# Early sigmoids between the last gate tiles, magnitudes and one quantisation by ScalarE

## The edit

The eight early sigmoids, behind the last row of x, are interleaved with the last six gate tiles' copies. Their magnitudes are taken apart from them: five at the start of step 9, one at the start of step 10, two at the end; they get a buffer of their own. In the second block the magnitudes of the second third of the gate go from VectorE (two instructions) to ScalarE (eight, in the first four own steps). VectorE's gate scaling no longer stands behind the wait for the up copies. The own rows' sigmoid quantisation and product stand ahead of VectorE's last reduction, and the quantisation of that product goes from VectorE (two instructions) to ScalarE (one).

```diff
--- before.py
+++ after.py
@@ -84,6 +84,7 @@
         TILE_STEPS = -(-TILES // TILES_PER_STEP)
         PEAK_STEP = FIRST_TILE_STEP + TILE_STEPS
         GATE_STEPS = (PEAK_STEP, PEAK_STEP + 1, PEAK_STEP + 2)
+        EARLY_MAGNITUDES = (range(0, 5), range(5, 6), range(6, NCH))
         TOKEN_PARTS = 4
         SIDE_BANKS = 2
         half_step = -(-PLAIN_PER_STEP // 2)
@@ -163,7 +164,7 @@
         h_first = sb("h_first", [P, OWN])
         h_split = sb("h_split", [P, 2, OWN], F32R)
         diag = [[sb(f"x_diag{i}", [P, G, OWN, K], F32R) for i in range(2)], [sb("h_diag", [P, G, OWN, K], F32R)]]
-        grid_part = [shared["x_grid_part"], sb("h_grid_part", [P, OWN, P])]
+        grid_part = [sb("x_grid_part", [P, OWN, P]), sb("h_grid_part", [P, OWN, P])]
         keep = sb("keep", [P, OWN // 2, P])
         links = [shared["x_links"][:, :].rearrange("p (n a) -> p n a", a=CHAIN), sb("h_links", [P, OWN, CHAIN])]
         sums = [sb("x_sums", [P, OWN]), sb("h_sums", [P, OWN])]
@@ -599,8 +600,12 @@
                     if slot == 5:
                         bias_tokens()
                 elif t in GATE_STEPS:
-                    for n in gates_in_slot(t, slot):
-                        gate_tile(n)
+                    if slot == 0 and GATE_STEPS.index(t):
+                        for n in EARLY_MAGNITUDES[GATE_STEPS.index(t) - 1]:
+                            early_magnitude(n)
+                    if t < EXACT - 1:
+                        for n in gates_in_slot(t, slot):
+                            gate_tile(n)
                 else:
                     for i in in_slot(slot, step_tiles(t)):
                         tile(t, i)
@@ -613,7 +618,10 @@
                 nc.scalar.activation(shared["sig"][0][:, s], gate[:, s], ACT.Sigmoid, scale=scale[:, GATE:GATE + 1]) \
                     .then_inc(early_sigmoids, 1)
 
-                act.wait_ge(prefix_ready[X], PARTS * EXACT)
+            def early_magnitude(n):
+
+                act.wait_ge(gate_copied, n + 1)
+                s = slice(n * CH, (n + 1) * CH)
                 nc.scalar.activation(shared["gate_abs"][:, s], gate[:, s], ACT.Abs).then_inc(early_magnitudes, 1)
 
             act.wait_ge(units_set, 2)
@@ -668,8 +676,14 @@
                         make_x_odd(t + 1, HALVES.index(half))
                 for slot in range(slot + 1, SLOTS_PER_STEP):
                     side_work(t, slot)
-            for n in range(NCH):
-                early_sigmoid(n)
+                if t == EXACT - 1:
+                    late_gates = [n for slot in range(SLOTS_PER_STEP) for n in gates_in_slot(t, slot)]
+                    for n in range(NCH):
+                        early_sigmoid(n)
+                        if n < len(late_gates):
+                            gate_tile(late_gates[n])
+                    for n in EARLY_MAGNITUDES[2]:
+                        early_magnitude(n)
 
         @block.vector
         def _(dve):
@@ -998,6 +1012,7 @@
     OWN_STEPS = T - EXACT
     TILES = M * NCH
     SIGMOID_STEPS = (M - 1) * NCH // 2
+    MAGNITUDE_STEPS = NCH // 2
     with ExitStack() as ctx:
         def sb(name, shape, dt=F32):
             return ctx.enter_context(nc.sbuf_tensor(name, shape, dt))
@@ -1031,10 +1046,11 @@
         own_z, own_state = sem("own_z"), sem("own_state")
         up_y, up_copied = sem("up_y"), sem("up_copied")
         own_y, own_y_copied = sem("own_y"), sem("own_y_copied")
-        sig_ready = sem("sig_ready")
+        sig_ready, magnitude_ready = sem("sig_ready"), sem("magnitude_ready")
         own_tokens_ready = sem("own_tokens_ready")
         own_integers = {k: sem(f"own_{k}_integers") for k in ("gate", "up")}
         own_sig, own_o = sem("own_sig"), sem("own_o")
+        own_products, own_gs_integers = sem("own_gs_products"), sem("own_gs_integers")
         down_ready, summed, stored = sem("down_ready"), sem("summed"), sem("stored")
         v_op = sem("v_op")
 
@@ -1119,6 +1135,10 @@
                 nc.scalar.activation(sig[m][:, s], gate[:, m, s], ACT.Sigmoid, scale=scale[:, GATE:GATE + 1]) \
                     .then_inc(sig_ready, 1)
 
+            def magnitude(n):
+                m, s = chunk(n)
+                nc.scalar.activation(gate_abs[m][:, s], gate[:, m, s], ACT.Abs).then_inc(magnitude_ready, 1)
+
             def upper(n):
                 m, s = chunk(n)
                 act.wait_ge(up_y, n + 1)
@@ -1143,6 +1163,9 @@
                 if i < SIGMOID_STEPS:
                     sigmoid(NCH + 2 * i)
                     sigmoid(NCH + 2 * i + 1)
+                    if i < MAGNITUDE_STEPS:
+                        magnitude(NCH + 2 * i)
+                        magnitude(NCH + 2 * i + 1)
                 else:
                     upper(i - SIGMOID_STEPS)
             for n in range(OWN_STEPS - SIGMOID_STEPS, TILES):
@@ -1152,6 +1175,9 @@
             nc.scalar.activation(flat(own["sig"][:, :, :]), own_int["gate"], ACT.Sigmoid,
                                  scale=scale[:, GATE:GATE + 1]).then_inc(own_sig, 1)
             own_values("up", UP)
+            act.wait_ge(own_products, 1)
+            nc.scalar.activation(own_int["gate"], flat(own["gate"][:, :, :]), ACT.Copy, scale=inv[:, GS:GS + 1]) \
+                .then_inc(own_gs_integers, 1)
 
         @block.gpsimd
         def _(pool):
@@ -1208,14 +1234,15 @@
 
                 if m:
                     dve.wait_ge(sig_ready, m * NCH)
+                if m == 1:
+                    dve.wait_ge(magnitude_ready, NCH)
                 op(v.tensor_scalar(sig_int[:, m, :], sig[m], 65536.0, 65535.0, ALU.mult, ALU.min))
                 loose(v.tensor_tensor_reduce(out=sig[m], in0=gate_abs[m], in1=sig_int[:, m, :],
                                              op0=ALU.mult, op1=ALU.max, scale=1.0, scalar=0.0,
                                              accum_out=gs_amax[:, m:m + 1]))
 
             gate_sig(0)
-            for m in range(1, M):
-                magnitudes(m)
+            magnitudes(M - 1)
             for m in range(1, M):
                 gate_sig(m)
             settle()
@@ -1224,28 +1251,31 @@
             dve.wait_ge(peak_shared, 1)
             scales(col(GS), real=factor[:, col(GS)])
 
+            def own_gate_sig():
+
+                dve.wait_ge(own_sig, 1)
+                op(v.tensor_scalar(own_int["sig"], own_values["sig"], 65536.0, 65535.0, ALU.mult, ALU.min))
+                dve.wait_ge(own_integers["gate"], 1)
+                v.tensor_tensor(own_values["gate"], own_int["gate"], own_int["sig"], ALU.mult).then_inc(own_products, 1)
+
             def gs_up(m):
 
+                op(v.tensor_scalar(gs_int[:, m, :], sig[m], inv[:, col(GS)], None, ALU.mult))
+                if m == M - 1:
+                    own_gate_sig()
                 dve.wait_ge(up_copied, (m + 1) * NCH)
-                op(v.tensor_scalar(gs_int[:, m, :], sig[m], inv[:, col(GS)], None, ALU.mult))
                 loose(v.tensor_tensor_reduce(out=sig[m], in0=up_abs[:, m, :], in1=gs_int[:, m, :], op0=ALU.mult,
                                              op1=ALU.max, scale=1.0, scalar=0.0, accum_out=o_amax[:, m:m + 1]))
 
             gs_up(0)
             dve.wait_ge(own_state, OWN_STEPS)
             quantise_own(own_tokens, HS).then_inc(own_tokens_ready, 1)
-            for m in range(1, M):
-                gs_up(m)
+            gs_up(1)
+            gs_up(M - 1)
             settle()
             v.tensor_reduce(peak[:, col(O)], o_amax[:, :], AX.X, ALU.max).then_inc(peak_ready, 1)
 
-            dve.wait_ge(own_sig, 1)
-            op(v.tensor_scalar(own_int["sig"], own_values["sig"], 65536.0, 65535.0, ALU.mult, ALU.min))
-            dve.wait_ge(own_integers["gate"], 1)
-            op(v.tensor_tensor(own_values["gate"], own_int["gate"], own_int["sig"], ALU.mult))
-
-            op(v.tensor_scalar(own_values["gate"], own_values["gate"], inv[:, col(GS)], -QMAX - 1.0, ALU.mult, ALU.max))
-            op(v.tensor_scalar(own_int["gate"], own_values["gate"], QMAX, None, ALU.min))
+            dve.wait_ge(own_gs_integers, 1)
             dve.wait_ge(own_integers["up"], 1)
             loose(v.tensor_tensor(own_values["up"], own_int["up"], own_int["gate"], ALU.mult))
             op(v.tensor_tensor(factor[:, col(O)], scale[:, col(GS)], scale[:, col(UP)], ALU.mult))
@@ -1278,8 +1308,7 @@
         shared = {k: ctx.enter_context(nc.sbuf_tensor(k, s, F32)) for k, s in shapes.items()}
 
         shared["x_links"] = ctx.enter_context(nc.sbuf_tensor("x_links", [P, OWN * CHAIN], F32))
-        shared["x_grid_part"] = ctx.enter_context(nc.sbuf_tensor("x_grid_part", [P, OWN, P], F32))
-        shared["gate_abs"] = shared["x_grid_part"][:, :, :].rearrange("p n k -> p (n k)").bitcast(I16)[:, 0:T * P]
+        shared["gate_abs"] = ctx.enter_context(nc.sbuf_tensor("gate_abs0", [P, T * P], I16))[:, :]
         shared["sig"] = [shared["x_links"][:, 0:T * P]]
         shared["gate"] = ctx.enter_context(nc.sbuf_tensor("gate", [P, M * T * P], I16))
         exact_and_plain(nc, inp, shared)
```

## What the kernel has to compute

```python
# recurrence over T = 32 steps, 128 rows, width 128: h = tanh(x_t @ Wx + b + h @ Wh)
hs = scan(step, cond_1024, x)
# feed-forward with quantised values (16 bit; one scale per whole tensor, from its maximum)
x1   = act_qdq(hs)
up   = act_qdq(x1 @ lpbq_dequant(w_up).T)      # 128 -> 384
gate = act_qdq(x1 @ lpbq_dequant(w_gate).T)
sig  = fixed_qdq_u16(sigmoid(gate))
gate = act_qdq(gate * sig)
o    = act_qdq(gate * up)
out  = x + o @ lpbq_dequant(w_down).T
```

## Where the time went without the edit

| | us |
|---|---|
| time, median of 3 runs (lowest to highest) | 491.05 (489.34 to 491.54) |
| the profiled execution, its own time | 492.61 |
| its span on the slowest core (cores: 484.7 to 490.8) | 490.8 |
| VectorE busy | 425.4 (87%) |
| ScalarE busy | 388.9 (79%) |
| TensorE busy, matmuls | 320.6 (65%) |
| GpSimd busy | 79.4 (16%) |
| second block's first instruction | 421.1 |

### Profiler output for the unedited kernel

How to read it: one execution, slowest core, us unless ns; L and a number is a source line. 1 busy time by engine, 2 the same in 40 slices (tenths; PEclk the granted TensorE clock), 3 DMA queues, 4 the chain that set the end, 5 groups by cost and what they waited for, 6 DMA issues and landing times. The chain is left out here.

```text
span 490.8 us, 4571 instructions; the slowest of 8 cores (484.7 to 490.8 us)
## 1 busy us (share of the span) xinstructions
PE 320.6 (65%) x1417; PEld 232.1 (47%) x1417; DVE 425.4 (87%) x653; ACT 388.9 (79%) x781; POOL 79.4 (16%) x48
## 2 busy tenths in 40 slices
PE   0582784783774585975875975956867913689923
PEld 0572773682663462562553552654543701456403
DVE  6886879889997998599899899899987876697996
ACT  5279669769789687998897898898698997674860
POOL 0063014013021242130140140140110110000000
PEclk9996587786985585995995996976797976576976
DMA  8300000000000000000000000000000000000000
GB/s 210 119 1 1 0 1 0 0 2 0 1 1 0 0 1 2 0 0 2 0 0 0 1 1 0 1 1 0 1 1 1 1 0 1 21 0 0 1 0 22
DMA packets 2041, 4.86 MB, mean 10 GB/s; under 512 B 480, under 2 KB 1120, under 8 KB 1888
## 3 DMA queue, kind: packets, MB, share of 16 engines
q1 hardware_dynamic: 2016, 4.56, 3.3%
HBM read 4.30 MB, written 0.26 MB: 9 GB/s over the span
## 5 line engine op out<-in xcount | busy, mean ns | idle before, releaser
L548 ACT ACTIVATE x_links<-x_links 128x383 f32<-128x383 f32 x176 | 89.9, 536 | 3.2 <-POOL x_links L343 3.2
L343 POOL TENSOR_SCALAR x_links<-x_links 128x1016 f32<-128x1016 f32 x22 | 39.6, 1799 | 276.8 <-DVE x_links L742 184.0
L752 DVE TENSOR_REDUCE h_sums<-h_links 128x8 f32<-128x3064 f32 x22 | 72.5, 3338 | 6.6 <-ACT h_links L535 6.5
L432 PE MATMUL side<-hs_all,wT 128*128 128x512 f32 x96 | 54.6, 690 | 28.3 <-ACT gate L581 26.8
L386 PE MATMUL x_prod<-x_diag,st_hh 128*128 128x256 f32 x88 | 40.2, 456 | 21.4 <-ACT x_grid_part L515 21.3
L742 DVE TENSOR_TENSOR_SCAN x_links<-keep,x_grid_part 128x1024 f32<-128x1024 f32 x22 | 50.9, 2314 | 2.5 <-ACT x_grid_part L515 2.5
L742 DVE TENSOR_TENSOR_SCAN h_links<-keep,h_grid_part 128x1024 f32<-128x1024 f32 x22 | 50.4, 2330 | 0.1
L522 ACT COPY x_links<-x_prod 128x512 f32<-128x512 f32 x44 | 37.6, 861 | 8.5 <-PE x_prod L386 7.6
L528 ACT ACTIVATE x_links<-x_links 128x512 int8<-128x512 uint8 x22 | 42.7, 1943 | 0.7
L372 PE MATMUL x_prod<-ones,bias_in 128*128 128x512 f32 x44 | 25.6, 582 | 26.0 <-DVE x_diag L263 17.7
L581 ACT ACTIVATE gate<-side,scale 128x512 f32<-128x512 f32 x48 | 33.1, 708 | 10.4 <-PE side L432 10.1
(11 more groups left out here) (187 smaller groups left out, 935.7 us busy)
## 6 DMA issues: line engine op xcount, KB each, us to landing
hs_all<-in_xT_all SPq DMA_DIRECT2D x1, 2048.0 KB, 11.0
gate<-in_w_ffn SPq DMA_DIRECT2D x1, 576.0 KB, 12.1
gate<-in_x_rep SPq DMA_DIRECT2D x1, 352.0 KB, 3.3
gate<-in_wx_rep SPq DMA_DIRECT2D x1, 256.0 KB, 5.5
gate<-in_wh_rep SPq DMA_DIRECT2D x1, 256.0 KB, 5.7
xT_own<-in_xT_own SPq DMA_DIRECT2D x1, 256.0 KB, 12.3
x_own<-in_x_own SPq DMA_DIRECT2D x1, 256.0 KB, 2.4
out<-x_own SPq DMA_DIRECT2D x2, 128.0 KB, 1.9
```

The costliest lines, as they stand in the source:

```text
L343: nc.gpsimd.tensor_scalar(minus_slots(c)[:, rows, 0:P - 1], prefix_slots(c)[:, rows, 0:P - 1], -1.0, 1.0, ALU.mult, ALU.mult).then_inc(neg ...
L432: nc.tensor.matmul(side[n % SIDE_BANKS][:, :], wT[:, j, m, :], token_chunk(c), start=True, stop=True).then_inc(y_ready, 1)
L548: nc.scalar.activation(row, row, ACT.Copy, accum_out=sums[X][:, n:n + 1]).then_inc(x_rows_summed, 1)
L752: return v.tensor_reduce(sums[H][:, rows], links[H][:, rows, 0:CHAIN - 1], AX.X, ALU.add)
```

## Expected

The prediction took ScalarE to bound the seam between the kernel's halves. It summed 6.2 us saved there - 0.2 for the sixth magnitude - 0.4 in the second half = 5.6 us, giving 485.4 us, range 481.8 to 488.6.

## Measured

Faster: a run takes 1.1% less time than it did.

The kernel with the change takes 485.9 us, the median of four runs (483.03 to 486.71), against 491.3 us before in the same series (489.34 to 492.3). The ratio is 0.9885, 95% interval 0.984 to 0.9929: 5.4 us faster, where 5.6 us were forecast and 485.4 us was the predicted time. The profiled execution took 486.71 us, its slowest core (core 4) 484.9 us.

What follows compares the result with a forecast made beforehand.

Steps and rivals of the forecast that it cites:

- The cause of the gain: Seam between the halves: ScalarE, its bound, was to end near 414.6 us instead of 420.8 us, 6.2 us saved.
- The sum: Seam on ScalarE: 1.28 + 8 x 0.61 + 6 x 0.6 + 2 x 0.52 = 10.8 us, plus about 0.8 us for TensorE.
- One table load: Seam: ScalarE was to start the table load, 1.28 us, at 402.9 us, then fill its waits with sigmoids.
- The magnitudes moved ahead of steps 9 and 10: Five, 2.7 us, were to fit 3.25 us of ScalarE's idle time; the sixth to cost about 0.2 us.
- The second block gains little: Second half: VectorE's 3.5 us of magnitudes and 2.0 us of quantising were to become waits, about 0.4 us lost.
- The step that missed: First four own steps: two magnitudes (1.03 us) each on ScalarE were to end the chain about 1.4 us later.
- the way to a slower kernel: Own steps: TensorE's clock stays low for six further steps, 7.5 us, ending at 492.9 us; chance of slower 0.04.
- What balanced it: End of the second half: the 2.0 us of quantising taken off VectorE was to become waits.

## Looking back

### Why the prediction was right, and where a step missed

**The cause of the gain.** ScalarE ended the first block. Before, behind x's last row, it waited for TensorE between six gate tiles, then loaded a table and ran eight sigmoids and eight magnitudes. The change puts the sigmoids into the waits and takes six magnitudes away, and the stretch from x's last row to the second block falls from 18.33 to 12.21 us on average over the cores: 6.1 us, and 6.2 us were predicted. With this part alone the stretch was 12.21 us as well and the kernel took 487.0 us, 4.0 us less than before (ratio 0.9924, 0.9896 to 0.9952, which overlaps that of the whole change, 0.984 to 0.9929); with the second block's part alone it took 490.9 us, no gain (ratio 1.0, 0.9984 to 1.0016). The result, 5.4 us, is the stretch, with the second block unchanged in length (66.83 and 66.88 us). The remaining 0.7 us is within what executions differ by: the mean end of x's last row, behind nearly the same work, lay anywhere from 397.9 to 400.5 us in the eight profiled executions.

**The two halves of the stretch.** With the sigmoids interleaved and all eight magnitudes behind them the stretch was 15.23 us, so interleaving gives 3.1 us and moving six magnitudes 3.0 us. Averaged over cores and executions, though, the whole span was 482.4 us with the magnitudes behind and 481.1 us with them moved, so only about half of the second gain reached the end; where the rest went is not fully shown. The sum missed one size: a gate tile at the low clock had been put at 1.5 us, and the copies stand 1.71 us apart. On cores with that clock the stretch is 12.7 us, on those whose clock rises earlier 11.8 to 12.1 us. On the slowest core it fell by 5.45 us (18.13 to 12.68 us) for the 6.2 us of the sum; that the mean came within 0.1 us is partly luck.

**One table load.** A single load of 1.28 us stands ahead of the first sigmoid, and none between the copies, sigmoids and magnitudes, nor at the tanhs that follow.
**The magnitudes moved ahead of steps 9 and 10.** Five were to fit a 3.25 us wait and the sixth to cost 0.2 us. The five left 0.65 us of wait. The steps did not get longer: 32.3 us from step 9 to step 10 before, 32.0 us after. A cost as small as 0.2 us can't be seen beside the differences between cores (31.4 to 32.6 us).

**The second block gains little.** The prediction let the 5.5 us of work taken off VectorE turn into waits and expected 0.4 us lost. The mean loss was 0.05 us, and on the slowest core VectorE's waits up to its last reduction grew by 4.7 us. But the size came out by luck: a loss by the clock and a gain on VectorE, neither of them in the sum, cancelled, as the next two paragraphs show. On the slowest core 0.5 us was lost (67.56 to 68.03 us), and that was not the own steps, which ended at 37.0 us before and after: the last quantisation started 0.7 us earlier, and the second half of the projection down took 2.77 us at a granted clock of 0.50, for 1.62 us at 0.93.

**The step that missed** is the price of the two magnitudes in each of the first four own steps. It had been worked out as ScalarE's time against its idle times, 1.4 us on the chain of own steps, and TensorE's clock was left as a chance on both sides. Against the kernel before, the own steps ended 1.9 us later on average (36.2 for 34.3 us). With those magnitudes back on VectorE the kernel took 483.4 us and the own steps ended 4.8 us earlier on average (31.4 for 36.2 us). The larger share is the clock. On a typical core TensorE, waiting on ScalarE's longer turns, was 2.3 us busy of 4 us at the full clock, and the low clock followed for 13 us. Without the magnitudes TensorE was half busy too (1.94 of 4 us), but later, and about 4 us were low. The low clock lengthens the steps in which ScalarE has little else to do: the eleventh to thirteenth own step took 2.56, 2.56 and 2.0 us, for 1.4, 1.3 and 1.3 us at the full clock. When otherwise idle TensorE was given five extra matmuls in that stretch, with ScalarE's work unchanged, the own steps of four cores ended at 31.6 instead of 36.1 us, and the kernel took 483.1 us. Of the 5.4 us between 30.65 us (magnitudes on VectorE) and 36.07 us, 4.5 us are therefore the clock and about 1 us ScalarE's own time; the split is approximate, as some of the 30.65 us ran at the low clock too. This is the mechanism that the prediction had named as the way to a slower kernel, six more steps at the low clock for 7.5 us. It came about on most cores, at 4.5 us, but not as a loss on the slowest: four of eight cores had already ended their own steps at 36.9 to 37.0 us before the change, and with it seven of eight did so at 36.1 to 37.0 us. Why the low clock held for 13 us in one kernel and 4 us in the other is not shown. The Trainium skill has the direction of it (TensorE: Matmul & The Clock Gate, What's actually happening): "the default state is throttled, and activity releases the throttle". The run with the added matmuls agrees: the mean granted clock of all cores was 0.820 with them and 0.810 without, and the block was shorter.

**What balanced it.** The second block came out even because another part of the change paid. Cores whose own steps end at the same 30.6 us can be compared between the kernel with the first block's part alone and the one with the second third's magnitudes back on VectorE. On them the earlier own product and its quantisation by ScalarE moved the start of the last quantisation from 57.83 to 55.89 us. That is 1.9 us, about the length of the two VectorE instructions of 1.02 and 0.96 us that are gone. The prediction had turned these into waits too. For the most part they are, but only where the own steps are late: there the last quantisation starts 22.7 us behind the last own step, for 23.5 us before.

### What to carry to other kernels

Behind a last wait, look for work of the bounding engine that can stand in its waits or in an earlier step's idle time: the sum of the durations gave the mean gain of the stretch within 0.1 us, and that of the slowest core within 0.8 us. Before moving work onto an engine that is in a short loop with TensorE, see what TensorE does meanwhile: 1 us added to each of four turns cost about 1 us in itself and 4.5 us by the clock. And look inside a stage whose length hasn't changed: the second block, 66.83 us before and 66.88 us after, held a loss and a gain, and was 2.8 us longer than it had to be.

### What was not expected of the hardware

Adding work to TensorE shortened the block: five matmuls whose result nobody reads took it from 66.72 to 64.08 us.

The granted clock sorts the cores of one execution into groups whose stages agree to 0.1 us: before the change the own steps ended at 31.2 us on three cores, at 32.8 us on one and at 36.9 to 37.0 us on four, with the same program and data of the same shape. What puts a core into its group at the start of the second block was not settled.
